# Two-layer conditioned mixture of experts: layer 1 scatters both choices of a quarter together and merges two row buffers at load

**Trace summary.** One profiled execution on the slowest core, in us unless ns is written; L12 is line 12 of the kernel. 1 busy time (PEld: TensorE's weight loads), 2 busy tenths in 40 slices (PEclk: granted clock), 3 DMA queues, 4 the chain that ended last, 5 costly groups with the idle time before them and its releaser, 6 DMA issues.

```text
span 529.5 us, 9983 instructions
## 1 busy us (share of the span) xinstructions
PE 448.9 (85%) x3128; PEld 386.0 (73%) x3130; DVE 240.5 (45%) x708; ACT 247.1 (47%) x593; POOL 256.7 (48%) x272
## 2 busy tenths in 40 slices
PE   6987889956999998799997979928999999999900
PEld 4877745634777785477786869928999999999900
DVE  2434485323555564244768756312333233323227
ACT  2334485202555552356556434403555555555425
POOL 3003577771655554500246777760555555655520
PEclk9989999997999999899999689978999999999965
DMA  9999921112222220700001111113234325331069
GB/s 255 398 312 364 389 60 52 50 55 50 74 71 72 78 60 17 233 2 2 11 30 41 47 51 45 55 40 101 66 116 123 102 73 141 110 79 35 30 178 311
DMA packets 66130, 57.96 MB, mean 109 GB/s; under 512 B 9484, under 2 KB 53151, under 8 KB 66098
## 3 DMA queue, kind: packets, MB, share of 16 engines
q1 hardware_dynamic: 58402, 43.99, 27.7%
q0 software_dynamic: 7168, 12.51, 7.3%
q10 hardware_dynamic: 528, 1.05, 0.6%
HBM read 30.28 MB, written 29.47 MB: 113 GB/s over the span
## 4 chain that ended last, share of the span: by engine, by line
PE 63%; issue 10%; POOL 10%; DVE 7%; DMA 5%; ACT 2%; SPq 1%; POOLq 1%; DVEq 0%; ACTq 0%
PE PS L1459 13%; PE PS L1145 8%; PE PS L1189 6%; POOL rows L568 5%; PE PS L1381 4%; POOL rows L536 4%; PE PS L1268 4%; PE PS L1447 4%; PE PS L1449 4%; PE PS L1448 4%; PE PS L1253 2%; PE PS L1254 2%; PE PS L1255 2%; PE PS L1368 2%; PE PS L1206 2%
## 5 line engine op out<-in xcount | busy, mean ns | idle before, releaser
L586 POOL DMA_INDIRECT back<-grp_y,grp_i x80 | 79.7, 996 | 71.4 <-DVE grp_y L1102 57.5
L568 POOL DMA_INDIRECT rows<-disp,slot x64 | 64.9, 1013 | 67.5 <-DVE slot L946 48.5
L1459 PE MATMUL PS<-w2r,act 128*128 128x128 f32 x640 | 77.7, 275 | 0.0
L1459 PEld LDWEIGHTS PS<-w2r,act 128*128 128x128 f32 x640 | 74.8, 192 | 0.0
L735 ACT ACTIVATE act<-PS,b1r 128x256 f32<-128x256 f32 x160 | 62.6, 474 | 14.7 <-PE PS L1449 14.7
L547 POOL DMA_INDIRECT back<-act,blk_i x48 | 47.0, 979 | 41.7 <-DVE act L906 20.9
L1102 DVE TENSOR_TENSOR grp_y<-PS,b2r 128x256 f32<-128x256 f32 x40 | 17.0, 425 | 89.6 <-PE PS L1459 86.9
L596 ACT ACTIVATE xh<-PS 128x256 fp32r<-128x256 f32 (+1 forms) x48 | 20.0, 417 | 73.1 <-PE PS L1145 73.1
L1447 PE MATMUL PS<-xh,w1h 128*128 128x256 f32 x160 | 48.4, 303 | 0.0
L1449 PE MATMUL PS<-xh,w1l 128*128 128x256 f32 x160 | 45.0, 281 | 0.0
L1448 PE MATMUL PS<-xl,w1h 128*128 128x256 f32 x160 | 44.9, 281 | 0.0
(11 more groups left out here) (215 smaller groups left out, 947.5 us busy)
## 6 DMA issues: line engine op xcount, KB each, us to landing
rows<-zrow SPq DMA_DIRECT2D x32, 258.0 KB, 5.0
grp_x<-rows SPq DMA_DIRECT2D x40, 129.0 KB, 2.5
w_raw<-in_f_gate_up SPq DMA_DIRECT2D x8, 512.0 KB, 7.7
back<-zrow SPq DMA_DIRECT2D x8, 512.0 KB, 6.7
back<-back SPq DMA_DIRECT2D x16, 256.0 KB, 4.5
blk_x<-rows SPq DMA_DIRECT2D x48, 64.5 KB
acc<-in_x SPq DMA_DIRECT2D x8, 256.0 KB, 5.2
y0g<-back SPq DMA_DIRECT2D x8, 256.0 KB, 3.4
```

Of the source, the lines that this page charges most:

```text
L568: gp.indirect_dma_start(rows1, bass.IndirectOffsetOnAxis(ap=slot[:, k, t:t + 1], axis=0), disp[:, t, :], None, bounds_check=E1 * CAP - 1, ...
L586: gp.indirect_dma_start(back1, bass.IndirectOffsetOnAxis(ap=grp_i[v % NX][:, u:u + 1], axis=0), grp_y[k][:, u, :], None, bounds_check=last ...
L1459: last = mm(PS[5 + k][:, u * P:(u + 1) * P], act[k][:, c, u * P:(u + 1) * P], w2r[e][:, c, :], start=c == 0, stop=c == C1 - 1)
```

**Old kernel.**

| what | value |
|---|---|
| time, median of 3 | 534.15 us (532.14 to 535.21) |
| profiled execution, its own time | 532.08 us |
| its span | 529.5 us |
| TensorE busy, 250 to 285 us (conditioning) | 34.13 of 35 us, granted clock 1.00 |
| TensorE busy, 285 to 300 us | 11.66 of 15 us, clock 0.69 |
| TensorE busy, 318 to 346 us (shared feed-forward) | 28.00 of 28 us, clock 1.00 |
| TensorE busy, 346 to 358 us | 2.00 of 12 us, clock 0.75 |
| TensorE busy, 380 to 500 us (experts) | 120.00 of 120 us, clock 1.00 |
| VectorE busy, 250 to 285 us; 380 to 420 us | 25.67 of 35 us; 13.05 of 40 us |
| GpSimd busy, 318 to 346 us | 21.34 of 28 us |

**Reference program.**

```python
x = x + _L0_ffn_ref(_L0_cond_ref(x, itok_B_0_15, ...), ...)     # layer 0: top-1 of 16 experts + shared
x = x + _L1_ffn_ref(_L1_cond_ref(x, itok_B_0_8, ...), ...)      # layer 1
# x is (128, 32, 128): N = 4096 tokens, H = 128
def _L1_cond_ref(hidden_states, language_ids, W1, b1, W2, b2, gamma, beta):
    h = jax.nn.relu(einsum('bsh,bha->bsa', hidden_states, W1[language_ids]) + b1[...])
    x = hidden_states + einsum('bsa,bah->bsh', h, W2[language_ids]) + b2[...]
    normed = (x - mean) * jax.lax.rsqrt(var + LN_EPS)
    return normed * gamma[...] + beta[...]
def _L1_ffn_ref(...):                        # H 128, F 512, E 8, capacity 1280
    gates = jax.nn.softmax(x @ router_w)
    mask1 = one_hot(argmax(gates)); mask2 = one_hot(argmax(gates * (1.0 - mask1)))
    pos1 = cumsum(mask1) - mask1
    mask1 = mask1 * (pos1 < capacity)
    pos2 = cumsum(mask2) - mask2 + sum(mask1)
    mask2 = mask2 * (pos2 < capacity)
    g1, g2 = sum(gates * mask1), sum(gates * mask2), each divided by g1 + g2
    # an expert takes its kept tokens in rows pos1 and pos2 of its 1280 rows
    hmid = silu(expert_in @ w1 + b1); expert_out = hmid @ w2 + b2
    y = einsum('nec,ech->nh', combine, expert_out)
    shared = silu(x @ sw1 + sb1) @ sw2 + sb2
    return y + SHARED_SCALE * shared
```

**Patch.**

- Both choices of a quarter are found, ranked and scattered together. Second choices are ranked from zero and placed from the end of their expert's rows downward, in a second buffer, `rows1b`, so they need no count of first choices. Both buffers are zeroed beforehand (20 stores more).
- The second choice is taken from the logits, less their maximum, rather than from the softmax.
- First choices of a quarter are found at the start of the following round (5, 7, 9) and their slots made in rounds 6, 8 and 10, where before it was at the end of rounds 4, 6, 8 and in rounds 5, 7, 9. Rank products stand at the start of their round.
- At load, both buffers' groups are read, and VectorE adds the second to the first, times 0 or 1 for each row (1 where the row lies beyond the count of first choices).
- Logits and transposes back become one product: the right operand is the identity with the router's weights beside it (136 columns), in PS6 and PS7. ScalarE's copy of the rows waits for VectorE's copy of the logits and is two instructions.
- Softmax, counts and weights are spread over the shared feed-forward.

```diff
+    rows1b = nc.dram_tensor("rows1b", (E1 * CAP, ROW), fp32).ap()
...
-            for r in range(0, E1 * CAP, P * 4):
-                sp.dma_start(rows1[r:r + P * 4, :].rearrange("(p a) r -> p (a r)", p=P),
-                             zrow[:, 0:zw]).then_inc(zero1, 16)
+            for rows in (rows1, rows1b):
+                for r in range(0, E1 * CAP, P * 4):
+                    sp.dma_start(rows[r:r + P * 4, :].rearrange("(p a) r -> p (a r)", p=P),
+                                 zrow[:, 0:zw]).then_inc(zero1, 16)
...
                 sp.dma_start(grp_x[k][:, :, :], at(rows1_q, m)).then_inc(gx_ld[k], 16)
+                sp.dma_start(grp_z[k][:, :, :], at(rows1b_q, m)).then_inc(gx_ld[k], 16)
...
-                for h in range(2):
-                    sp.wait_ge(sc1[k][h], 16 * (NT // 2))
+                sp.wait_ge(sc1[k], 16 * NT)
...
+            gp.tensor_copy(idr1[:, 0:P], ident[:, :])
+            gp.tensor_copy(idr1[:, P:P + E1], rt1[:, :]).then_inc(idr_ready, 1)
...
-            pool.wait_ge(zero1, 16 * (E1 * CAP // (4 * P) + TOP_K * T // (8 * P)))
-            HT = NT // 2
-            for k in range(TOP_K):
-                for t in range(NT):
-                    if k == 0 and t % RT == 0:
-                        pool.wait_ge(slots1, t // RT + 1)
-                        pool.wait_ge(b_tk, (t + RT) // G)
-                    if k == 1 and t == 0:
-                        pool.wait_ge(slots1, NT // RT + 1)
-                    gp.indirect_dma_start(rows1, bass.IndirectOffsetOnAxis(ap=slot[:, k, t:t + 1], axis=0),
-                                          disp[:, t, :], None, bounds_check=E1 * CAP - 1,
-                                          oob_is_err=False).then_inc(sc1[k][t // HT], 16)
-                    if (k, t) in ((0, NT - 8), (1, HT - 8)):
-                        h = k
-                        pool.wait_ge(sc1[0][h], 16 * HT)
-                        half = slice(h * HT, (h + 1) * HT)
-                        gp.tensor_scalar(disp[:, half, H:ROW], codes[:, half].unsqueeze(2), float(-T), None,
-                                         ALU.add).then_inc(codes1, 1)
-                        pool.wait_ge(codes1, h + 1)
+            pool.wait_ge(zero1, 16 * (TOP_K * E1 * CAP // (4 * P) + TOP_K * T // (8 * P)))
+            for r in range(NR):
+                pool.wait_ge(slots1, r + 1)
+                pool.wait_ge(b_tk, (r + 1) * RT // G)
+                for k, rows in ((0, rows1), (1, rows1b)):
+                    for t in range(r * RT, (r + 1) * RT):
+                        gp.indirect_dma_start(rows, bass.IndirectOffsetOnAxis(ap=slot[:, k, t:t + 1], axis=0),
+                                              disp[:, t, :], None, bounds_check=E1 * CAP - 1,
+                                              oob_is_err=False).then_inc(sc1[k], 16)
...
             def copy_rows(m):
-                eng.wait_ge(b_bt, m + 1)
-                cp(disp[:, m * G:(m + 1) * G, 0:H],
-                   PS[6][:, :].rearrange("p (i h) -> p i h", h=H)).then_inc(b_tk, 1)
+                eng.wait_ge(b_lc, m + 1)
+                for j in range(2):
+                    ins = cp(disp[:, m * G + 2 * j:m * G + 2 * j + 2, 0:H],
+                             PS[6 + j][:, 0:2 * (P + E1)].rearrange("p (i c) -> p i c", c=P + E1)[:, :, 0:P])
+                ins.then_inc(b_tk, 1)
...
-            eng.wait_ge(ex_in, 1)
-            sc.activation(t1[:, 0:NT * E1], t1[:, 0:NT * E1], ACT.Exp).then_inc(ex_out, 1)
-            eng.preload_act_table(ACT.Silu)
             for n in range(1, NG):
                 shared1_silu(n)
+                if n == 2:
+                    eng.wait_ge(ex_in, 1)
+                    sc.activation(t1[:, 0:NT * E1], t1[:, 0:NT * E1], ACT.Exp).then_inc(ex_out, 1)
+                    eng.preload_act_table(ACT.Silu)
...
-            def choice_slots(k, i0, n, pos):
-
-                cols = slice(k * WE + i0 * E1, k * WE + (i0 + n) * E1)
-
-                link(v.scalar_tensor_tensor(out=keep[:, cols], in0=pos, scalar=float(CAP), in1=mask[:, cols],
+            def quarter(r):
+                return slice(r * RT * E1, (r + 1) * RT * E1)
+
+            def chosen(a, r, k):
+                return et(a[:, r * KQ + k * E1 * RT:r * KQ + (k + 1) * E1 * RT], RT)
+
+            def first_choices(r):
+                dve.wait_ge(b_lc, 2 * r + 2)
+                first_max(lg, E1, t2, chosen(mask, r, 0).rearrange("p e i -> p i e"), r * RT, RT)
+
+            def second_choices(r):
+                cols = quarter(r)
+                one, two = (chosen(mask, r, k).rearrange("p e i -> p i e") for k in range(TOP_K))
+                link(v.tensor_tensor(te(t1[:, cols], E1), te(lg[:, cols], E1),
+                                     bc(m1[:, r * RT:(r + 1) * RT].unsqueeze(2), [P, RT, E1]), ALU.subtract))
+                link(v.scalar_tensor_tensor(out=te(t2[:, cols], E1), in0=one, scalar=-BIG, in1=te(t1[:, cols], E1),
+                                            op0=ALU.mult, op1=ALU.add))
+                link(v.tensor_scalar(t2[:, cols], t2[:, cols], FLOOR, None, ALU.max))
+                first_max(t2, E1, t1, two, r * RT, RT)
+                both = slice(r * KQ, (r + 1) * KQ)
+                link(v.tensor_tensor_scan(seen[:, both], rst1[:, :], mask[:, both], 0.0, ALU.mult, ALU.add))
+                v.engine_nop().then_inc(mk1, 1)
+
+            def quarter_slots(r):
+                dve.wait_ge(pe_rank1, r + 1)
+                both = slice(r * KQ, (r + 1) * KQ)
+                pos = PS[7][:, 3 * P:3 * P + KQ]
+                last = et(seen[:, both], RT)[:, :, RT - 1]
+                if r == 0:
+                    v.tensor_copy(before[:, :], last).then_inc(cnt_ready, 1)
+                else:
+                    v.tensor_tensor(before[:, :], before[:, :], last, ALU.add).then_inc(cnt_ready, 1)
+                dve.wait_ge(cnt_ready, r + 1)
+                link(v.scalar_tensor_tensor(out=keep[:, both], in0=pos, scalar=float(CAP), in1=mask[:, both],
                                             op0=ALU.is_lt, op1=ALU.mult))
-                link(v.tensor_tensor(et(t3[:, cols], n), et(pos, n), bc(baseE[:, :].unsqueeze(2), [P, E1, n]),
-                                     ALU.add))
-                if k == 0:
-                    v.engine_nop().then_inc(b_rk, 1)
-                link(v.tensor_tensor(t3[:, cols], t3[:, cols], keep[:, cols], ALU.mult))
-                link(v.tensor_reduce(slotF[:, k, i0:i0 + n], by_t(t3[:, cols], n), AX.X, ALU.add))
-                v.tensor_scalar(slot[:, k, i0:i0 + n], slotF[:, k, i0:i0 + n], float(DROP), None,
+                link(v.tensor_tensor(chosen(t3, r, 0), et(pos[:, 0:E1 * RT], RT),
+                                     bc(baseE[:, :].unsqueeze(2), [P, E1, RT]), ALU.add))
+                link(v.tensor_tensor(chosen(t3, r, 1), bc(baseE2[:, :].unsqueeze(2), [P, E1, RT]),
+                                     et(pos[:, E1 * RT:KQ], RT), ALU.subtract))
+                link(v.tensor_copy(lg[:, WE + r * E1 * RT:WE + (r + 1) * E1 * RT], pos[:, E1 * RT:KQ]))
+                v.engine_nop().then_inc(b_rk, 1)
+                link(v.tensor_tensor(t3[:, both], t3[:, both], keep[:, both], ALU.mult))
+                link(v.tensor_reduce(slotF[:, :, r * RT:(r + 1) * RT],
+                                     t3[:, both].rearrange("p (k e i) -> p k i e", k=TOP_K, i=RT), AX.X, ALU.add))
+                v.tensor_scalar(slot[:, :, r * RT:(r + 1) * RT], slotF[:, :, r * RT:(r + 1) * RT], float(DROP), None,
                                 ALU.add).then_inc(slots1, 1)
-
-            def first_choices(r):
-                cols = slice(r * RT * E1, (r + 1) * RT * E1)
-                first_max(lg, E1, t2, by_t(mask[:, cols], RT), r * RT, RT)
-                link(v.tensor_tensor_scan(seen[:, cols], rst1[:, :], mask[:, cols], 0.0, ALU.mult, ALU.add))
-                v.engine_nop().then_inc(mk1, 1)
-
-            def first_slots(r):
-                dve.wait_ge(pe_rank1, r + 1)
-                last = et(seen[:, r * RT * E1:(r + 1) * RT * E1], RT)[:, :, RT - 1]
-                if r == 0:
-                    link(v.tensor_copy(before[:, :], last))
-                else:
-                    link(v.tensor_tensor(before[:, :], before[:, :], last, ALU.add))
-                choice_slots(0, r * RT, RT, PS[7][:, WE:WE + RT * E1])
 
...
-                if (n - 3) * G % RT == 0 and n > 3:
-                    first_slots((n - 3) * G // RT - 1)
+                if n >= 6 and n % 2 == 0:
+                    quarter_slots((n - 6) // 2)
+                if n >= 5 and n % 2 == 1:
+                    first_choices((n - 5) // 2)
+                    second_choices((n - 5) // 2)
...
-                    v.tensor_copy(lg[:, m * G * E1:(m + 1) * G * E1], PS[7][:, 0:G * E1]).then_inc(b_lc, 1)
-                    if (m + 1) * G % RT == 0:
-                        dve.wait_ge(b_lc, m + 1)
-                        first_choices((m + 1) * G // RT - 1)
-
+                    for j in range(2):
```

(185 more changed lines are left out.)

**Forecast.** It took the chain through GpSimd's 64 scatters to bound the gate before the experts, and TensorE the expert loop. Terms: -1.7 + 2.0 = +0.3 us, so no change, 534.5 us; range 529.5 to 540.

**Outcome.** New time over old: 1.0044, so close to no change.

| | before | changed |
|---|---|---|
| time, median of 34 runs | 533.98 us | 535.19 us |
| profiled execution, its span | 529.5 us | 534.5 us |
| first scatter of layer 1 to the last | 260.76 to 354.47 us | 274.26 to 356.26 us |
| first transposes for the experts | 359.08 us | 362.15 us |

The ratio is 1.0044, 95% interval 1.0025 to 1.0063: 0.44% slower, some 2.3 us of 534 (the medians differ by 1.2), and inside the forecast. The 41 us of second scatters that stood behind the last group are gone from there, and the gate in front of the experts (the wait of the first transposes for all 64 scatters) opens no earlier.

The account below looks back on a forecast made before the run.

Parts of the forecast that it names:

- both halves of the change: At the gate before the experts: last scatter 1.7 us earlier, against 2.0 us given back; sum +0.3 us, no change.
- The main cause: GpSimd before the experts' gate: 1.28 us per scatter, 82 us for all 64 however ordered; fewer waits, but a later beginning.
- The later start: First scatter of layer 1: from 260.76 to 270.6 us, with slots made one round later, after group 7's low part.
- all slips: Conditioning rounds: about 3 us more VectorE work and ScalarE's row copies waiting for VectorE's logits; estimated slip 1.5 us.
- The scatters themselves: GpSimd never runs dry after the first scatter: 63 x 1.28 = 80.9 us, last scatter at 351.5.
- The last scatter before: Kernel before, GpSimd: last scatter taken as issued at 353.18 us, so the changed kernel's would come 1.7 us earlier.
- Doubled loads and the merge: In front of the first transposes for the experts: give about 1.5 to 2 us back.
- the merges fit beside the loop: Expert loop: stays TensorE-bound, with the merges' 0.6 us per group fitting beside it.
- off the path: TensorE: the fused product saves about 0.3 us a group, which was said not to lie on the path.
- The second zeroed buffer: Zeroing of the second buffer: written long before it is read; no cost put in the sum.

**Why the prediction was right.**

It said no change, 534.5 us against 534.15, with a range of 529.5 to 540, and that both halves of the change would cancel at the gate in front of the experts. The time came out at 535.19 us, ratio 1.0044 (1.0025 to 1.0063). The mechanism was right; the closeness of the figure is in part luck, as errors of 1 to 3 us in its terms offset each other.

- **The main cause, as forecast.** The experts start when 64 row scatters are done, GpSimd needs 1.28 us for most of them (82.0 us from the first to the last, in one unbroken run), and the change starts them later by what it takes out of the middle. The holes were worth 93.7 - 82.0 = 11.7 us. The first scatter moved by 46.67 - 34.87 = 11.8 us, counted from the start of the conditioning's second product of group 0 (as all such times here, because layer 0 alone was 1.7 us longer in the profiled execution). The last scatter therefore moved by 0.1 us. This is shown by one run: with choices, ranks and slots put back one round earlier and all else of the change kept, the first scatter came 9.8 us earlier, the last 9.5, and the kernel took 523.81 us, 0.981 of the kernel before. So the change has 10 us in it, and its own placing of choices, ranks and slots gives them away.
- **The later start was mis-sized: 9.8 us forecast, 11.8 measured.** The forecast took 8.3 for the slots made one round later, behind the low part of group 7 (VectorE's subtraction of the rounded input from the input), and 1.5 for all slips. In the changed kernel that low part ended 3.2 us later than in the kernel before (271.24 - 227.59 = 43.65 for 266.33 - 225.89 = 40.44), and from there to the first scatter it took 3.0 us where 2.8 were forecast. What was missed: the choices, over 4 us of VectorE work, stand in front of the normalization of their round, which began 3.4 us after its product was done (264.07 for 260.7); the logits copied at the end of that round, ScalarE's copy of the rows behind them, its cast for group 7, and then the low part and the slots all inherit this. The placing alone, the run above shows, is 46.67 - 36.86 = 9.8 us of the later start; the other 36.86 - 34.87 = 2.0 us come with the rest of the change. Moving only the ranks to a later place on TensorE left the first scatter where it was (46.67 us both times), though TensorE's stops of 6.2 and 3.8 us in front of them fell under 1: the ranks are over about 2 us before VectorE comes to the slots, and they are not what the slots wait for. The Trainium skill says on its page "PSUM — Partial Sum Buffer" (Terms) that TensorE and another engine must not be on the same bank, in the same group of 32 partitions, at once; that bears on why the ranks wait for a copy out of their bank at all, and no run here tried them without it.
- **The scatters themselves took 1.1 us longer than forecast.** The forecast took 63 steps of 1.28 us and wrote 80.9 us (the product is 80.6); the changed kernel took 82.0, as a few scatters last 1.1 to 1.4 us. Start and steps together put the last scatter 3.1 us behind the forecast.
- **The last scatter before was read one too early, and this hid part of that.** The forecast took 353.18 us for it, from the chain, where the last one shows only as its transfer; it is at 354.47. With the right row its own sum would have said 3.0 us gained and not 1.7; 0.1 came. The misreading pulled the forecast towards the measured time, by luck.
- **Doubled loads and the merge: 1.5 to 2 us forecast, 1.3 measured** (5.89 us from the last scatter to the first transposes for 4.61), and nothing in the expert loop, which takes 129.49 us with and without them. VectorE's busy time from 380 to 500 us rose from 37.54 to 55.91 us, TensorE stayed at 120.00 of 120: the forecast that the merges fit beside the loop held. Without the second load and the merge the kernel took 532.42 us, 2.8 less than the changed kernel (3.9 by the ratios to the kernel before, give or take 2).
- **Not forecast: the clock at the gate.** The shared down product behind the first transposes took 6.20 us, for 4.87 before and 3.57 at the full clock, after a stop of 4.99 us. In the trace without the second load it stood 2.80 us and the product took 3.57. But a longer stop is not a dearer one (4.87 us followed a stop of 11.09), so that the load and the merge cause the slower product is not shown; it rests on single traces and was not tried by itself.
- **What the traces add up to.** From the conditioning to the end of the span the changed kernel's profiled execution is 3.3 us longer: 0.1 at the last scatter, 1.3 to the first transposes, 1.25 from there to the first down product (the clock), 0.7 less in the loop (130.23 us before, 129.49 after), and 1.4 more from the last down product to the end. The last is no price of the change as far as the runs tell: two other kernels that load both buffers took 30.85 and 31.21 us there, the kernel before 30.85, the changed one 32.27. The measured difference is 1.2 us by the medians and 2.3 by the ratio, too small to be shared out with certainty.
- **TensorE's own stops did not matter**, as forecast ("off the path"): with the two in front of the ranks nearly gone the kernel took 535.19 us, the same, and waited 11.31 us at the gate for GpSimd.
- **The second zeroed buffer** was said to be harmless, and the traces agree. From the end of layer 0's first big product to the conditioning it is 212.71 us with the 20 stores more and 212.92 without; the 1.7 us that the profiled layer 0 is longer lie before 15 us, and those stores begin at 51.7. No run tried it alone.

**What to carry to other kernels.**

Where an engine has a fixed price for each of many operations and a gate waits for the last, count price times number from the first start; filling holes pays only if the start stays where it is. When work is moved off the end into a pipelined stage, look at what stands behind it in that round on the same engine: here four microseconds of choices in front of a normalization delayed copies, a cast and, through them, the slots. And when several limits lie close together (GpSimd's last scatter at 346.2, TensorE's shared work until 349.9 and VectorE's work behind it until 352.9 in the fastest kernel here), taking out one gives no more than the distance to the next.

**What the runs showed of the hardware.**

- One indirect scatter of 128 rows of 516 bytes holds GpSimd for 0.98 us and the next follows 0.30 later, the same in layer 0 and in layer 1, beside an idle or a busy VectorE; a few took 1.1 to 1.4. The last landed 2.29 us after its start. The Trainium skill gives on its page "DMA: Bandwidth & Descriptors" (Anatomy of one DMA — SWDGE (gpsimd) path) about 2.0 us plus the bytes at 436 GB/s for one DMA issued by GpSimd: an estimate of 2.15 us for these 66 KB, with which this trace agrees within 0.15.
- What a stop costs through TensorE's clock did not grow with the stop. The same shared down product (3.57 us at the full clock) took 3.57 after a stop of 2.80 us, 5.20 after 3.19, 6.20 after 4.99, 4.87 after 11.09 and 5.27 after 11.31. The granted clock read 0.69 from 346 to 362 us in the kernel before, whose stop was long, and 0.98 there and 0.83 from 362 to 380 in the changed one: the lower of the two levels (1.2 and 2.4 GHz) was granted partly in the stop in one case, and after it in the other.
- Nor did two equal stops cost the same. In front of the ranks of round 6 TensorE stood 6.17 us in the changed kernel and 6.19 in the one without the second load. The same work behind, to the end of the second product, took 8.36 us in the first (268.66 to 277.02, granted clock 0.76) and 11.94 in the second (265.60 to 277.54, clock 0.50, the lower level throughout). So 3.6 us of difference between two traces can be the clock's alone.
- The first big product of layer 0, the same in five kernels, took 3.67, 5.34, 5.22, 4.92 and 3.67 us. On its page "TensorE: Matmul & The Clock Gate" (What's actually happening) the Trainium skill calls the number of slow matmuls at the start of a kernel run-variable. These five traces agree with that; they are of five kernels, and no kernel was profiled twice.
